# A graph network on one core: selected tiles spread over the whole block, two pairs of one-hots made a block early, and a new order of the preparation

**Profile.** One profiled execution on the slowest core, in us unless ns is written; L12 is line 12 of the kernel. 1 busy time (PEld: TensorE's weight loads), 2 busy tenths in 40 slices (PEclk: granted clock), 3 DMA queues, 4 the chain that ended last, 5 costly groups with the idle time before them and its releaser, 6 DMA issues.

```text
span 13541.5 us, 178477 instructions
## 1 busy us (share of the span) xinstructions
PE 11600.2 (86%) x56329; PEld 9791.0 (72%) x56329; DVE 7162.8 (53%) x15368; ACT 8573.9 (63%) x15277; POOL 10036.3 (74%) x10563
## 2 busy tenths in 40 slices
PE   1699999999957999999955999999993899999993
PEld 1577777777736888888844888888872788888883
DVE  2344454444434555666543656555552555666554
ACT  0466666666635777777734777777762677777772
POOL 6577777777777777777777777777777777777776
PEclk9899999999978999999977999999996999999996
DMA  7233333333312222222221222222221222222221
GB/s 225 50 66 66 66 66 66 66 66 66 63 29 39 49 49 49 49 49 44 49 42 29 49 44 49 49 49 49 49 45 25 44 49 49 49 47 45 49 49 36
DMA packets 586440, 733.64 MB, mean 54 GB/s; under 512 B 279291, under 2 KB 499419, under 8 KB 553309
## 3 DMA queue, kind: packets, MB, share of 16 engines
q0 software_dynamic: 335584, 184.08, 12.3%
q1 hardware_dynamic: 210059, 492.06, 11.8%
q10 hardware_dynamic: 40688, 56.23, 1.2%
HBM read 428.25 MB, written 303.29 MB: 54 GB/s over the span
## 4 chain that ended last, share of the span: by engine, by line
POOL 46%; PE 29%; issue 17%; ACT 3%; DMA 2%; DVE 2%; POOLq 0%; ACTq 0%; SPq 0%; DVEq 0%
POOL ringg L756 39%; PE psum L882 13%; PE psum L989 7%; PE psum L925 4%; PE psum L914 3%; POOL nd_all L756 3%; POOL ad_d L760 2%; PE psum L903 2%; DMA scan_d<-ringg 1%; POOL ring L756 1%; ACT apart L1044 1%; ACT apart L1144 1%; POOL xd_d L760 1%; POOL digit_f L756 1%; DMA ringg<-table_d,index 1%
## 5 line engine op out<-in xcount | busy, mean ns | idle before, releaser
L989 PE MATMUL psum<-parts,onehot_t 128*128 128x476 f32 x37800 | 8328.2, 382 | 616.0 <-ACT onehot_t L1150 457.0
L989 PEld LDWEIGHTS psum<-parts,onehot_t 128*128 128x128 f32 x37800 | 7182.2, 190 | 1761.5 <-ACT onehot_t L1150 516.6
L756 POOL DMA_INDIRECT ringg<-table_d,index x6969 | 6599.2, 947 | 2123.5 <-issue 2121.4
L1144 ACT ACTIVATE apart<-keyb,iota_key 128x256 bf16<-128x256 f16 x9450 | 3902.2, 493 | 0.0
L1150 ACT ACTIVATE onehot_t<-apart,onesn 128x1792 fp32r<-128x1792 bf16 x1350 | 2422.7, 1795 | 1326.5 <-PE psum L989 1314.1
L756 POOL DMA_INDIRECT ring<-in_x,index x2623 | 2519.2, 960 | 978.3 <-issue 830.4
L1633 DVE TENSOR_TENSOR xt_sb<-psum,h_sb 128x952 f32<-128x952 f32 x1350 | 1537.8, 1139 | 1882.3 <-PE psum L989 1859.8
L882 PE MATMUL psum<-parts,onehot_t 128*128 128x448 f32 x8400 | 1915.7, 381 | 53.5 <-DVE parts L1406 53.5
L882 PEld LDWEIGHTS psum<-parts,onehot_t 128*128 128x128 f32 x8400 | 1605.5, 197 | 161.6 <-issue 54.0
L1637 DVE TENSOR_REDUCE ringg<-xt_sb 128x68 f32<-128x952 f32 x1350 | 1546.0, 1145 | 46.4
L1696 DVE TENSOR_TENSOR_SCAN ringg<-psum,sumc,ringg 128x64 f32<-128x64 f32 (+1 forms) x5202 | 1356.3, 330 | 5.5
(11 more groups left out here) (222 smaller groups left out, 4249.7 us busy)
## 6 DMA issues: line engine op xcount, KB each, us to landing
scan_d<-ringg SPq DMA_DIRECT2D x150, 1152.0 KB
ringg<-table_d,index POOLq DMA_INDIRECT x6969
keyb<-keys_d SPq DMA_DIRECT2D x150, 576.0 KB, 5.6
xd_d<-ringg ACTq DMA_DIRECT2D x1, 51568.0 KB, 155.8
ringg<-xd_d SPq DMA_DIRECT2D x50, 1024.0 KB, 4.9
scan_d<-nd_all SPq DMA_DIRECT2D x50, 1024.0 KB, 4.3
ring<-in_edge_attr SPq DMA_DIRECT2D x49, 1024.0 KB
ring<-in_x,index POOLq DMA_INDIRECT x2623
```

Source lines behind the costliest of these rows:

```text
L756: pool.indirect_dma_start(out=rows, out_offset=None, in_=table, in_offset=bass.IndirectOffsetOnAxis(ap=index, axis=0)).then_inc(signal, 16)
L989: last = pe.matmul(sel_ps[i % RS][:, t, :], onehot_t[:, (k0 + i) % RT, c, t * P:(t + 1) * P], parts[:, part, c * C1 * FG:(c + 1) * C1 * FG ...
L1144: last = act.activation(apart[:, i % RE, c, :], keys, ACT.Square, bias=iota_key[:, c:c + 1])
```

**Timings so far.**

| What | Value |
|---|---|
| median of 3 runs | 13555.56 us (13553.84 to 13555.92) |
| profiled execution: its own time, its span | 13543.41 us, 13541.5 us |
| busy in the whole span: TensorE, VectorE, ScalarE, GpSimd | 86%, 53%, 63%, 74% |
| busy from 1500 to 2500 us: TensorE, VectorE, ScalarE, GpSimd | 934.25, 493.78, 671.39, 738.28 us |
| busy from 400 to 450 us: TensorE, VectorE, ScalarE, GpSimd | 0.00, 2.66, 0.00, 29.97 us |
| granted TensorE clock from 1500 to 2500 us | 0.95 of full speed |

**Task.**

```python
rol, col = (edge_index[0], edge_index[1])
e_feat = jnp.concatenate([x[rol], x[col], edge_attr], axis=-1)
h = jax.nn.relu(e_feat @ W1 + b1)
v = h @ W2 + b2
x_cand = jax.ops.segment_max(v, col, num_segments=num_nodes)
return jnp.maximum(x_cand, x[:, -v.shape[-1]:])
```

**Change tried.** The tiles of the next block are made in two of every three steps (0, 1, 3, 4, ... 15, 16) instead of steps 2 to 13. ScalarE makes pairs 2 to 5 of the next block in steps 1, 4, 7 and 10, and pairs 0 and 1 of the block after that in steps 13 and 16. TensorE's wait for the selected rows stands in front of the step that first reads them (13) instead of the first step. In the preparation the last 10 gathers of the first block come after the fine gathers, and the gathers of the second block after the scatters.

```diff
--- before.py
+++ after.py
@@ -55,6 +55,9 @@
     KG0 = 12
     KP0 = KG0 // 2
     PG0 = CB - KG0
+    LATE0 = 10
+    TILE_STEPS = [i for i in range(3 * KP0) if i % 3 < 2]
+    assert len(TILE_STEPS) == KG0 and 3 * KP0 <= GB + 2
     VG = 4
     PG = CB - KG
     C1 = 14
@@ -788,18 +791,23 @@
             pool.wait_ge(s_src, 48)
             copy_index(0, 0, CB)
             copy_index(1, CB, CB)
-            fetch(0, 0, PG0, 0, None, None, 0)
+            pool.wait_ge(s_index, 1)
+            pool.sem_inc(s_begun, 1)
+            for j in range(PG0 - LATE0):
+                gather_one(slot0[0][:, j, 0:D], x, index[:, 0, j:j + 1], s_xs[0])
             pool.wait_ge(s_rows, 1)
             pool.wait_ge(s_dstd, 32)
             for c in range(NV):
                 gather_one(fine[:, c, :], dst_d.rearrange("p (i w) -> (p i) w", w=W), fine_i[:, c:c + 1], s_fine)
-            fetch(1, CB, PG0, 1, 16 * PG0, None, CB)
+            for j in range(PG0 - LATE0, PG0):
+                gather_one(slot0[0][:, j, 0:D], x, index[:, 0, j:j + 1], s_xs[0])
             pool.wait_ge(s_x, 48)
             pool.wait_ge(s_idx, 1)
             pool.wait_ge(s_zero, 32)
             for c in range(NCOL):
                 scatter_one(xd_d, start_i[:, c:c + 1], xn[:, c, :], s_xscat)
             gather_one(x0[:, :], x, dst0_i[:, :], s_x0)
+            fetch(1, CB, PG0, 1, 16 * PG0, None, CB)
             with pool.Fori(1, ROUNDS - 1) as r:
                 fetch(0, r * (2 * CB), PG0, r * 2, r * (16 * PG0), r * (2 * GB) - GB, CB)
                 fetch(1, r * (2 * CB) + CB, PG0, r * 2 + 1, (r + 1) * (16 * PG0), r * (2 * GB), CB)
@@ -891,9 +899,9 @@
                 pe.wait_ge(s_xs[k], gathered)
                 pe.wait_ge(s_ed[k], attrs)
                 pe.wait_ge(s_fill, blocks + 1)
-                if n == CB:
-                    pe.wait_ge(s_row0, blocks * KG0 + KG0)
                 for i in range(groups + 2):
+                    if i == PG0 // GW and n == CB:
+                        pe.wait_ge(s_row0, blocks * KG0 + KG0)
                     if i < groups:
                         if base is not None:
                             pe.wait_ge(s_tc, base + (i - 1))
@@ -925,8 +933,8 @@
                             last = pe.matmul(v_ps[m % 2][:, j:j + 2, :], h_sb[:, g % 2, q * P:(q + 1) * P], w2_sb[:, :],
                                              start=True, stop=True)
                         last.then_inc(s_vp, 1)
-                    if n1 is not None and 0 <= i - 2 < KG0:
-                        tile0(n1, p1, 1 - k, i - 2)
+                    if n1 is not None and i in TILE_STEPS:
+                        tile0(n1, p1, 1 - k, TILE_STEPS.index(i))
 
             pe.wait_ge(s_parts0, 1)
             pe.wait_ge(s_wcs, 1)
@@ -1049,7 +1057,7 @@
                 act.activation(onehot_t[:, (k * KP0 + q) % RT, :, :], apart[:, (k * KP0 + q) % RE, :, :], ACT.Relu,
                                scale=-1.0, bias=onesn[:, 0:1]).then_inc(s_ohc0, 1)
 
-            def block0(k, base, blocks, n, stored, p1=None, use1=None):
+            def block0(k, base, blocks, n, stored, p1=None, p2=None, use2=None):
 
                 groups = -(-n // GW)
                 pieces = -(-groups // VG)
@@ -1077,21 +1085,25 @@
                         if m == 0 and stored is not None:
                             act.wait_ge(s_st0[k], stored)
                         act.activation(v_sb[k][:, j0:j1, :], v_ps[m % 2][:, 0:j1 - j0, :], ACT.Copy).then_inc(s_ev, 1)
-                    if p1 is not None and i % 2 == 0 and i // 2 < KP0:
-                        turn0(p1, 1 - k, i // 2, use1)
+                    if i % 3 == 1 and i // 3 < KP0 - 2 and p1 is not None:
+                        turn0(p1, 1 - k, 2 + i // 3, None)
+                    if i % 3 == 1 and KP0 - 2 <= i // 3 < KP0 and p2 is not None:
+                        turn0(p2, k, i // 3 - (KP0 - 2), use2)
 
             act.wait_ge(s_w, 16 * LOADS)
             act.activation(sc_out[:, :], ea_sb[:, :], ACT.Tanh).then_inc(s_te, 1)
             act.wait_ge(s_keyt, KT)
             for q in range(KP0):
                 turn0(0, 0, q, 16)
-            block0(0, None, 0, CB, None, KP0, 16)
-            block0(1, GB, 1, CB, None, 2 * KP0, 32)
+            for q in range(2):
+                turn0(KP0, 1, q, 16)
+            block0(0, None, 0, CB, None, KP0, 2 * KP0, 32)
+            block0(1, GB, 1, CB, None, 2 * KP0, 3 * KP0, 32)
             with act.Fori(1, ROUNDS - 1) as r:
                 for k in range(2):
                     block0(k, r * (2 * GB) + k * GB, r * 2 + k, CB, r * 16,
-                           r * (2 * KP0) + (k + 1) * KP0, (r + (k + 1)) * 16)
-            block0(0, (NB - 2) * GB, NB - 2, CB, (ROUNDS - 1) * 16, (NB - 1) * KP0, ROUNDS * 16)
+                           r * (2 * KP0) + (k + 1) * KP0, r * (2 * KP0) + (k + 2) * KP0, (r + 2) * 16)
+            block0(0, (NB - 2) * GB, NB - 2, CB, (ROUNDS - 1) * 16, (NB - 1) * KP0)
             block0(1, (NB - 1) * GB, NB - 1, CB, (ROUNDS - 1) * 16)
             block0(0, NB * GB, NB, TAIL, ROUNDS * 16)
 
```

**Outcome.** The kernel now needs 1.2% less time.

| What | Before | After |
|---|---|---|
| median | 13555.02 us | 13394.76 us (13390.18 to 13397.64) |
| ratio | | 0.9882, 95% interval 0.9864 to 0.9899 |
| span of the profiled execution | 13541.5 us | 13395.7 us |
| first gather behind the embedding stage (`fix`) | 3823.3 us | 3665.5 us |
| granted TensorE clock, 1500 to 2500 us | 0.95 | 0.99 |

The kernel became 160.3 us faster, 1.18%. All of it was won by the end of the embedding stage, which comes 157.8 us earlier in the profiled executions; what follows took 9718 us there before and 9730 after. It was won in two places.

The account below looks back on a forecast made before the run. The prediction took GpSimd's issuing of gathers to become the limit of the steady blocks. It summed 60 us from the preparation and 47 us from the blocks to 107 us, giving 13,449 us, range 13,405 to 13,510.

Parts of the forecast that it names:

- The preparation: Ahead of the embedding stage's blocks: second block's gathers go behind the scatters, first block starts about 60 us earlier; saving 55 to 65 us.
- the limit of the blocks: Steady blocks: GpSimd, nearly full with its own issuing, becomes the limit, so a block can win about 1.2 us at most.
- GpSimd's own block: Steady blocks: 1.266 us a gather, 65.8 us for 52, 66.1 with the index copy; gain taken 1.0 x 47 = 47 us.
- TensorE's loss: Steady blocks: TensorE waits 4.3 us a block for ScalarE's copy, mostly in steps without a tile; spreading covers part.
- The risk named against it: Steady blocks: second ScalarE passes wait for tiles; 0.6 us more in each of six turns means about 70 us, near 13,620 us.
- The total, 13,449 us: Whole kernel: 60 us from the preparation plus 47 from the steady blocks, 107 us saved; chance 0.9 faster.

**Why the forecast was right on one half and too small on the other.**

The main cause of the 160 us: the time TensorE itself needs for a block fell from 67.4 to 62.7 us, below the 65.4 us that GpSimd needs for 52 gathers, since tiles now cover ScalarE's making of the one-hots; and the first block starts 60 us earlier. Alone, the spread tiles with early one-hots won 103.6 us and the new order of the preparation 63.2 us. With the one-hots made early but the tiles left in their old steps, and the old order of the preparation, the blocks took 72.1 us and the kernel was 219.8 us slower, so the spread tiles are what the gain in the blocks needs.

- **The preparation was sized at 55 to 65 us: right.** With the new order alone the kernel took 13490.97 us, 63.2 less. The forecast read the first scatter before at 310.8 us; by GpSimd's timeline that is the fourth, and the first starts at 306.95. In the changed kernel it starts at 246.0, 61 us earlier. The first fill starts at 387 instead of 447 us, and the gathers that were moved fill a wait of GpSimd that was 86.1 us long and is 12.5 in the changed kernel.
- **GpSimd was forecast to become the limit of the blocks: right.** With 44 instead of 52 gathers a block, eight columns left unfetched, the changed kernel's blocks fell from 65.42 to 62.73 us and it took 13250.38 us.
- **GpSimd's own block was sized at 66.1 us, and the gain at 1.2 us a block at most, of which 1.0 was taken, 47 us in all: this step failed.** The blocks fell by 1.97 us, 95 us over 48, and GpSimd's own block, in the changed kernel, where it no longer waits, is 65.4 us. The forecast took all idle time labelled "issue" for GpSimd's own, and only the 19.4 us labelled as a wait for transposes as a wait. But GpSimd waited at the head of every block. Its timeline in the kernel before, at three heads in a row (idle time in front of a gather, and its label, in brackets):

```profile
1603.86 0.94 POOL L756 DMA_INDIRECT ring<-in_x,index  x1 [2.37 <-PE psum L903]
...
1671.48 0.94 POOL L756 DMA_INDIRECT ring<-in_x,index  x1 [2.35 <-issue]
...
1739.69 0.94 POOL L756 DMA_INDIRECT ring<-in_x,index  x1 [3.26 <-PE psum L903]
```

  The three are the wait at the same place of three blocks; the middle one is called "issue", while the gap between two gathers is 0.30 us. Added up from the timeline there are 48 such waits, 108.9 us in all, 26 of them, 47.1 us, labelled "issue". Less an ordinary gap each, 108.9 - 48 x 0.30 = 94.5 us were to be had, which is what the blocks won. The Trainium skill ("Perfetto Trace Analysis", Per-instruction lifecycle) says that an instruction's slice leaves out its wait for semaphores, on every engine; here such a wait shows only as a gap of 2.35 us, and its label is inferred.
- **TensorE's loss was put at 4.3 us a block of waiting for ScalarE's copy, of which spreading would cover a part: right, but not all of the loss.** The waits fell to 2.4 us a block. But behind the 3.94 us wait at the head the granted clock was 0.50 for 6.8 us, at one head in four for 3.4, which cost up to 3.0 us more. With that wait filled by idle matmuls the blocks that kept the clock took 64.7 instead of 67.4 us, although nothing was shortened. With the shorter waits and the clock at 1.00, as with 44 gathers a block, TensorE's block fell to 62.7 us. The clock's term was missing from the forecast. It entered the measured time little: by an estimate from these rows the shorter waits alone make 67.4 - (4.3 - 2.4) = 65.5 us, and GpSimd ended the fall at 65.4.
- **The risk named against it, that with two one-hot buffers each pair's second pass would wait for the tile of the same step and open waits behind it: seen, and small.** The waits are 0.3 to 0.7 us, 36.2 us in a millisecond against 63.9 before. They did not bring the clock down: with 44 gathers a block, where waits of 0.3 to 0.7 us are the only ones, the granted clock was 1.00 from 1500 to 2500 us.
- **The total, 13,449 us, was 54 us too high,** of which the blocks make 95 - 47 = 48.

**What to carry to other kernels.**

Where one engine (here ScalarE) serves another in every step and has a long task of its own besides, put independent work of the served engine beside that task: spread it over all steps, and check both ends of the loop's body, since moving the long task alone, with the tiles left where they were, moved the wait and cost 220 us. When a label says that an engine waits for nothing, look at the timeline at the loop's boundary before you take the time as its own: one gap of 2.3 us among 52 of 0.3 is a wait, whatever it is called. In a preparation, put first what starts the critical chain, and move what is not needed until later into the wait that this opens.

**What the runs showed of the hardware.**

In the kernel before, a wait of 3.94 us took TensorE from 2.4 to 1.2 GHz for 6.8 us, and 14 matmuls from 3.05 to 5.15 us: the idle 3.94 us cost another 3.0 us behind it. The price follows the length of the low clock: blocks with 6.8 us of it take 67.6 to 68.2 us, blocks with 3.4 us take 66.25, and with idle matmuls in place of the wait, and no low clock, a block took 64.7.

Shorter waits did both. Between 700 and 3590 us of the changed kernel there are 30 waits of 2.2 to 2.8 us for gathered rows; 14 of them came with 3.4 us at the low clock, 16 did not, and both kinds have waits of 2.35 us. In the kernel before with 18 idle matmuls put into the wait at the head, all 23 waits for gathered rows, of 2.4 to 3.2 us, came with it. Around one of 2.49 us, with two steps without a tile ahead of it and a further 0.33 us of idle time behind it, the windows of TensorE (length, busy, number of instructions, granted clock, DMA share, GB/s) show:

```profile
1663.30:1666.50 3.20, 2.84 (x16) 0.67 1.06 168
1666.50:1672.50 6.00, 6.00 (x20) 0.61 0.90 153
1672.50:1676.50 4.00, 4.00 (x24) 1.00 0.09 15
```

So the filling, put there to keep the clock up, itself ran at the low one here: the 18 matmuls took 6.05 us instead of 3.9, and in most of the other second blocks 4.5 to 4.7. What decides whether a wait of this length brings the low clock is not shown by these runs.
